# Moving the slot-row load of an expert step from the sync engine's queue to ScalarE's

**Trace summary.** The page is one execution under the profiler, slowest core; times in us unless marked ns, Lnnn a source line. Parts: engine busy times, 40 slices in busy tenths (PEclk is TensorE's granted clock), DMA queues, the critical chain, the costliest instruction groups (busy, mean ns, idle before and its releaser), DMA issues. The chain is left out here.

```text
span 5915.8 us, 97422 instructions
## 1 busy us (share of the span) xinstructions
PE 5261.3 (89%) x32604; PEld 4342.3 (73%) x32604; DVE 3513.0 (59%) x5756; ACT 2828.8 (48%) x4652; POOL 2391.7 (40%) x1925
## 2 busy tenths in 40 slices
PE   6988898998998999889899899879999999999865
PEld 3766776776776777667677677758888888888854
DVE  4556556556655756655655565556666666666642
ACT  2334344433433434434444343436666666666642
POOL 2332442433433334143343333323555655555630
PEclk9999999999999999999999999989999999999986
DMA  5863334324424424332432442324444444443349
GB/s 168 246 210 103 123 109 131 117 80 153 145 79 139 142 84 142 106 129 92 137 116 72 154 137 84 129 89 148 152 153 158 151 158 153 156 153 121 113 149 398
DMA packets 515723, 824.99 MB, mean 139 GB/s; under 512 B 52518, under 2 KB 375653, under 8 KB 513249
## 3 DMA queue, kind: packets, MB, share of 16 engines
q1 hardware_dynamic: 459360, 699.58, 35.9%
q0 software_dynamic: 38528, 86.65, 4.4%
q10 hardware_dynamic: 17408, 33.56, 1.5%
HBM read 509.95 MB, written 329.54 MB: 142 GB/s over the span
## 5 line engine op out<-in xcount | busy, mean ns | idle before, releaser
L574 POOL TENSOR_TENSOR toep<-dwt,pwt 128x512 f32<-128x512 f32 x512 | 685.5, 1345 | 978.1 <-PE V L729 944.9
L1474 PE MATMUL H<-rowt,w 128*128 128x512 f32 (+1 forms) x3456 | 818.7, 396 | 93.9 <-ACT hid L1545 70.5
L1474 PEld LDWEIGHTS H<-rowt,w 128*128 128x128 f32 x3456 | 642.9, 197 | 249.2 <-ACT hid L1545 85.9
L1488 PE MATMUL Y<-w,hid 128*128 128x256 f32 x6528 | 786.5, 280 | 1.9 <-DVE val L1597 1.9
L1488 PEld LDWEIGHTS Y<-w,hid 128*128 128x128 f32 x6528 | 773.6, 188 | 2.1 <-DVE w L1573 2.1
L674 PE MATMUL G<-xn,wq 128*128 128x512 f32 x1536 | 690.2, 605 | 31.7 <-DVE grid L1095 14.8
L729 PE MATMUL V<-conv_hi_a,toep_hi_a 128*128 128x256 f32 x2048 | 621.5, 303 | 87.7 <-issue 87.7
L729 PE MATMUL V<-conv_in,toep_hi_a 128*128 128x256 f32 x2048 | 596.1, 291 | 0.0
L674 PEld LDWEIGHTS G<-xn,wq 128*128 128x128 f32 x1536 | 289.5, 193 | 386.0 <-issue 332.1
L729 PEld LDWEIGHTS V<-conv_hi_a,toep_hi_a 128*128 128x128 f32 x2048 | 395.6, 193 | 119.0 <-issue 118.5
L1432 POOL TENSOR_TENSOR res<-res,val 128x1024 f32<-128x1024 f32 (+1 forms) x72 | 291.6, 4050 | 380.3 <-DVE val L1582 378.5
(11 more groups left out here) (221 smaller groups left out, 11414.4 us busy)
## 6 DMA issues: line engine op xcount, KB each, us to landing
spill<-grid SPq DMA_DIRECT2D x192, 578.0 KB, 2.8
conv_in<-spill SPq DMA_DIRECT2D x384, 289.0 KB, 4.2
w1s<-in_w SPq DMA_DIRECT2D x72, 1024.0 KB
w2s<-in_w SPq DMA_DIRECT2D x72, 1024.0 KB, 5.6
xt<-in_x SPq DMA_DIRECT2D x128, 512.0 KB, 3.5
slots<-q SPq DMA_DIRECT2D x81, 536.0 KB, 9.5
rows<-slots SPq DMA_DIRECT2D x64, 536.0 KB, 3.6
q_rows<-qe SPq DMA_DIRECT2D x128, 256.0 KB, 2.6
```

The costliest lines, as they stand in the source:

```text
L574: nc.gpsimd.tensor_tensor(matrices(n // 2)[0][:, n % 2, :, :].rearrange("p q (c s) -> p q c s", c=8), dwt[:, t_ % 2, g, :].rearrange("p (q ...
L1474: last = mm(Hb[f % 4][:, 0:128 * nj], w1[par][hw][:, k, 128 * f:128 * f + 128], rowt[par][hx][:, k, 0:128 * nj], start=k + hw + hx == 0, s ...
L1488: last = mm(Yb[i][:, at:at + 256], hid[par][hh][:, f, 128 * j:128 * j + 128], w2[par][hw][:, f, :], start=f + hh + hw == 0, stop=f + hh == FT)
```

**Old kernel.**

| | before |
|---|---|
| time, median of 3 (lowest to highest) | 5913.53 us (5910.84 to 5923.66) |
| profiled execution | 5917.65 us, span 5915.8 us |
| mean granted TensorE clock | 0.959 of full |
| TensorE matmul busy | 5261.3 us (89%) |
| VectorE busy | 3513.0 us (59%) |
| ScalarE busy | 2828.8 us (48%) |
| GpSimd busy | 2391.7 us (40%) |
| TensorE busy in 4200 to 5400 us (experts) | 1157.5 us of 1200 |

**Task.**

```python
# x (8, 256, 64, 64) -> 32768 tokens of 256; 8 experts of capacity 5120
def ffn(h, gate_w, gate_b, w1, b1, w2, b2):
    ...
    idx = argmax(probs)                   # one expert for each token
    kept = pos < C                        # its place in the expert's buffer
    buf = zeros((E, C, D)).at[idx, pos_safe].set(x, mode='drop')
    hmid = relu(einsum('ecd,edf->ecf', buf, w1) + b1[:, None, :])     # D 256, F 1024
    ybuf = einsum('ecf,efd->ecd', hmid, w2) + b2[:, None, :]
    y_tok = ybuf[idx, pos_g] * (prb * kept)[:, None]
    return nan_to_num(y_tok)
...
t = t + ffn(layer_norm(t), ...)
```

**Change tried.** The function that loads slot rows moves out of the sync engine's block and takes the engine that issues it. The first two row loads stay on the sync engine. In the steps, the row load of block m+2 is now issued by ScalarE, as the last thing of its step, behind its splits of w1 (block m+1) and w2 (block m), with the same three waits. The sync engine's step holds the w1 and the w2 load alone.

```diff
--- before.py
+++ after.py
@@ -1361,46 +1361,45 @@
 
             return q * 64 if not isinstance(q, int) else 64 * min(q, QUADS // 2) + 32 * max(q - QUADS // 2, 0)
 
+        def listed(eng, kind, m, four=True):
+
+            cell = keep[0:1, kind, m:m + 1] if isinstance(m, int) else keep[0:1, kind, bass.ds(m, 1)]
+            return eng.value_load(cell, min_val=0, max_val=(NE - 1, NE * NSB if four else 2 * NE * NSB)[kind])
+
+        def load_rows(eng, m, par, nj):
+            hold(eng, r_full[1], m + 1)
+            hold(eng, exp_done, m + 1)
+            hold(eng, picked, m + 1)
+            eng.dma_start(rows[par][:, 0:nj, :], D["slots"][bass.ds(listed(eng, 1, m, nj == 4) * (128 * nj), 128 * nj), :]
+                         .rearrange("(p j) d -> p j d", j=nj))\
+                .then_inc(rows_in[par], 16)
+
         @block.sync
         def _(sp):
             sp.dma_start(ident[:, :], D["con"][:, CON["ident"][0]:CON["ident"][1]]).then_inc(id_in, 16)
 
-            def listed(kind, m, four=True):
-                cell = keep[0:1, kind, m:m + 1] if isinstance(m, int) else keep[0:1, kind, bass.ds(m, 1)]
-                return sp.value_load(cell, min_val=0, max_val=(NE - 1, NE * NSB if four else 2 * NE * NSB)[kind])
-
             def load_w1(m, par):
                 hold(sp, w1_lo, m + 1)
-                e = bass.ds(listed(0, m), 1)
+                e = bass.ds(listed(sp, 0, m), 1)
                 sp.dma_start(w1s[:, :, :], D["w1"][e, :, :].rearrange("o (k p) f -> p (o k) f", p=128)).then_inc(w1_in, 16)
                 sp.dma_start(b1[par][:, :], D["b1"][e, :, :].rearrange("o p f -> p (o f)")).then_inc(w1_in, 16)
 
             def load_w2(m, par):
                 hold(sp, w2_lo, m + 1)
                 hold(sp, y_out[1], m + 1)
-                e = bass.ds(listed(0, m), 1)
+                e = bass.ds(listed(sp, 0, m), 1)
                 sp.dma_start(w2s[:, :, :], D["w2"][e, :, :].rearrange("o (k p) d -> p (o k) d", p=128)).then_inc(w2_in, 16)
                 sp.dma_start(b2[par][:, :], D["b2"][e, :].to_broadcast([128, CH])).then_inc(w2_in, 16)
 
-            def load_rows(m, par, nj):
-                hold(sp, r_full[1], m + 1)
-                hold(sp, exp_done, m + 1)
-                hold(sp, picked, m + 1)
-                sp.dma_start(rows[par][:, 0:nj, :], D["slots"][bass.ds(listed(1, m, nj == 4) * (128 * nj), 128 * nj), :]
-                             .rearrange("(p j) d -> p j d", j=nj))\
-                    .then_inc(rows_in[par], 16)
-
             load_w1(0, 0)
-            load_rows(0, 0, 4)
-            load_rows(1, 1, 4)
+            load_rows(sp, 0, 0, 4)
+            load_rows(sp, 1, 1, 4)
 
             def step(n, q, four):
                 par = four % 2
                 m = 2 * q + par
                 if is_block(n, 1):
                     load_w1(m + 1, 1 - par)
-                if is_block(n, 2):
-                    load_rows(m + 2, par, tiles(n, 2))
                 if is_block(n, 0):
                     load_w2(m, par)
 
@@ -1554,6 +1553,8 @@
                     high(m + 1, 1 - par, 0)
                 if is_block(n, 0):
                     high(m, par, 1)
+                if is_block(n, 2):
+                    load_rows(act, m + 2, par, tiles(n, 2))
 
             steps(act, step)
 
```

**Predicted.** TensorE was taken to set the expert stage's pace, idling mostly for ScalarE, itself late for w2s. Gains of 57 + 5 + 5 = 67 us, 63 counted, took 5913.5 to about 5850 us, range 5825 to 5882.

**After the run.** The kernel now needs 1.5% less time.

| | before | after |
|---|---|---|
| time, median of 4 | 5913.69 us | 5828.07 us (5817.97 to 5832.71) |
| ratio, 95% interval | | 0.985 (0.9834 to 0.9865) |
| span of the profiled execution | 5915.8 us | 5824.0 us |
| first to last transpose of slot rows | 1704.1 us | 1608.3 us |
| TensorE busy in 4200 to 5400 us | 1157.5 of 1200 us | 1200.0 of 1200 us |

The last two rows measure the expert stage alone: its span on the trace got 95.8 us shorter. What lies ahead of it is untouched by the change and came out 4.9 us longer in this profiled execution; in the eight kernels of this document, all with the same mixer, the first transpose starts between 3982.5 and 4009.6 us.

What follows compares the result with a forecast made beforehand.

Steps and rivals of the forecast that it cites:

- ScalarE late for w2, TensorE idle for it: Expert stage before the change: ScalarE idles 472.1 us before its 72 w2s splits, TensorE 57.1 us before 512-wide H products.
- w2s issued some 15 us earlier: Sync engine's step: the w2s load follows the w1 load directly, some 15 us earlier than behind the row load.
- ScalarE seldom waits for pick, and pays for the issue from its slack: End of ScalarE's step: pick already there; issuing rows adds 1 to 1.5 us, from 3.57 us of waiting for TensorE.
- The sum: Expert stage gain: 57 + 5 + 5 = 67 us, of which 63 counted, so 5913.5 becomes about 5850 us.
- some 5 us beside the recorded idle time, because a broken run loses time around the gap: Full steps, around gaps before H: broken runs of products lose further time, some 5 us gained (an estimate).
- Only 5 of the 36.8 us of idle time in the half steps go, since ScalarE is close to its limit there: Eight half blocks, before 256-wide H: ScalarE has about 15 us of work a step, so only some 5 us go.
- Nearly all of the 57.1 us of idle time ahead of H in the full steps goes: Full steps, before the 512-wide H products: nearly all of TensorE's 57.1 us of idle time goes.
- The strongest way to a slower kernel: GpSimd's scatters land later, pick over 6 us later, ScalarE stalls TensorE in most steps: 5940 us; slower overall had 0.04.

**Why the forecast had the mechanism right and the size too small.**

The forecast was 5850 us, 5825 to 5882; measured were 5828.07 us, a ratio of 0.985 (0.9834 to 0.9865), so 85.6 us gained where 63.5 were forecast, at the very edge of the range.

**Main cause.** In the kernel before, the w2 load stood in the sync engine's queue behind a row load that waits until GpSimd has made pick. (Pick is the copy of the token numbers out of the slot rows; a split writes the high half of the float32 weights; H is the product with w1, which ScalarE turns into `hid` and so empties; a full step is one of the 64 blocks of 512 slots, a half step one of the 8 of 256.) So w2 landed late, ScalarE split it late, and the first H tiles of the next block were emptied too late for TensorE, which has four banks for eight tiles and stops 5.77 us into H. In the kernel before, the 29 full steps with a gap inside H are those whose first hid ended 5.96 us or more behind the start of H; in the 33 without one it ended after 5.84 us or less. The change takes the row load out of that place. ScalarE's idle time ahead of its w2 splits fell from 472.1 to 0.1 us, TensorE became busy for 1200.0 of 1200 us where it had been for 1157.5, and the expert stage took 1608.3 instead of 1704.1 us from first to last slot transpose. That the place is the cause, and not the engine, is shown by the row load put back on the sync engine behind w2: 1607.2 us. That lateness is what costs is shown from both sides: with pick made earlier and the row load left where it was, the stage took 1604.2 us; with the row load on ScalarE and w2 made to wait for pick and 2 us more, 1679.0 us in the profiled execution, so 70.7 of the 95.8 us came back, and the whole kernel took 5908.6 us, 0.9987 (0.9969 to 1.0006) of before. The w2 load was still less late there, 8.8 us from pick to its split against 10.3, and 14 full steps had a gap against 29.

**ScalarE late for w2, TensorE idle for it: right.** The forecast read it from the idle times ahead of the w2 splits and ahead of H, and both went away.

**w2s issued some 15 us earlier: right.** It went from 3.3 to 17.6 us ahead of the next H, 14.3 us earlier.

**ScalarE seldom waits for pick, and pays for the issue from its slack: right in the full steps, wrong in the half steps.** In one full step pick was done at 4716.34 us, the w2 split ended at 4717.43, and the next ScalarE instruction started 0.2 us behind it. Over the 64 full steps such idle time came to 32.5 us, 0.5 us a step and 1.86 us at most, where 1 to 1.5 us a step was assumed; pick ended behind the split in 8 of them, by 0.17 us at most. In the step shown ScalarE then stood idle 4.63 us for TensorE, and with the w2 split done twice, 1.9 us more work a step, the stage took 1609.9 us, so the slack is real. In four of the half steps pick came later than ScalarE's splits, and the row load held ScalarE for 8.10, 5.22, 4.16 and 2.03 us. TensorE stood idle 6.3 us for hid in the half steps, and not at all for it there with the row load back on the sync engine behind w2.

**The sum: too small; this is the step that failed.** It was 57 us of idle time in the full steps, 5 us beside it and 5 us in the half steps, 67 us, of which 63 were counted. The stage gained 96.3 us by its rows: 49.0, 29.0 and 18.3 us for the three terms. The term "some 5 us beside the recorded idle time, because a broken run loses time around the gap" was the most mis-sized one, 5 us forecast and 29.0 measured; the half steps follow below. The H products got 31.5 us shorter in busy time (818.7 to 787.2 us), 29.0 us of it in the full steps. The timeline of before shows 29 full steps with a gap ahead of the second half of H. Behind 16 of them, with gaps of 0.24 to 1.56 us, the half took 5.86 us instead of 5.60: 0.26 us each. Behind the other 13, with gaps of 1.75 to 3.89 us, it took 7.16 to 8.29 us, together 96.6 us against 13 x 5.86 = 76.2: 20.4 us more. In five of those 13 stretches, read one by one, the granted clock is 0.68 to 0.80, thus partly at the lower of the two levels, 1.2 GHz instead of 2.4; in the kernel after it is 1.00 from 4200 to 5400 us. So 20.4 us went to the clock and 29 x 0.26 = 7.5 us to the break itself: 27.9 of the 29.0 us. Only the second kind was in the estimate. By the Trainium skill, page "TensorE: Matmul & The Clock Gate", Part 1, the gated clock is the default and the engine's activity releases it; the slow halves, each behind a stop of the engine, agree with that. A gap of a given length did not settle it, though: with w2 made to wait for pick and 2 us more, halves behind gaps of up to 2.62 us kept the full clock (1.00) and one behind a gap of 2.36 us had 0.77.

**Only 5 of the 36.8 us of idle time in the half steps go, since ScalarE is close to its limit there: too small.** Their idle time fell from 36.8 to 21.0 us and their products by 2.5 us, 18.3 us in all. I had summed ScalarE's work in a half step and taken it for its limit, though part of the time was the late w2 there too: with w2 waiting for pick, 37.6 us of idle time were there again, and 24.2 of them ended on hid.

**Nearly all of the 57.1 us of idle time ahead of H in the full steps goes: right, but for 8.1.** What is left ends on VectorE's w and rowt at the start of the stage, which the trace of before had as well (5.6 and 2.1 us) and should have been taken off.

**The strongest way to a slower kernel, that w2 delays GpSimd's scatters and so pick by over 6 us, until ScalarE, held by pick, stalls TensorE.** Part of it happened: GpSimd's wait for them in one step grew from 2.44 to 4.77 us, and pick, which started 5.0 us behind the start of the step's transposes before, started 7.4 us behind it (medians of the full steps). That is about 2.4 us, not 6, and ScalarE's slack takes it up in the full steps. In the half steps it does not: there the stall came about as described, 6.3 us of it in all.

**A wrong theory on the way.** I expected that w2 waiting for pick, with the rows still on ScalarE, would bring back nearly the whole loss. It brought 14 us of 96. Another 6.5 us stand behind the last transpose. The loss grows by steps, not by the microsecond: 0.7 us more of lateness cost 3.6 us in the stage, 1.4 us more another 53 us.

**The stage against the whole.** The stage gained 95.8 us and the medians 85.6 us. Of the 10.2 us between them, 4.9 are the stretch ahead of the stage, where the code is the same, and 0.9 go the other way behind the last transpose (225.0 and 224.1 us). The other 6.2 us are that the profiled execution of the kernel before took 5917.65 us, 4.0 above its median, and that of the kernel after 5825.83 us, 2.2 below. That the 4.9 us are mere variation between executions was not tested.

**What to carry to other kernels.**

An engine issues its loads in the order of its program, so a load that waits for a slow engine holds up all behind it: put the loads that nothing holds, and that are needed first, ahead. On a compute engine such a load holds up the engine's own work as well (here ScalarE for 8.10 us in one half step); placed at the end of the sync engine's step instead, it left the stage at 1607.2 us against 1608.3. Whether that costs anything is decided by a limit: compare when the late product is ready with the moment when the pacing engine runs out of free banks. When TensorE is the pacing engine, price a gap by the busy time of the products behind it as well as by the gap, since here a gap of 1.75 us was followed by 1.55 us of slower products, though where w2 was made to wait for pick and 2 us more, one of 2.62 us was not.

**What the hardware showed beyond that.**

VectorE's low split of w2 took 4246 ns on average after the change and 2506 ns before, about 4.49 us in almost all steps after and 2.29 us in most before; the equal split of w1 took 2285 ns in both. The rows fit VectorE and GpSimd taking turns. In 61 full steps after the change, GpSimd's add, its sum of `res` and `val`, started while the w1 split ran, took about 4.31 us and ended 2.25 to 2.27 us behind it, and the w2 split, started while the add ran, took 4.48 to 4.50 us and ended 2.13 to 2.16 us behind the add. In a half step in which the add came only afterwards, at 5514.14 us, it took 2.33 us, and the two splits, directly one behind the other, took 2.28 us each (5507.32, 5509.53). So each of the two seems to wait until the other's instruction is done; this was read from the rows and not tested. It did not hold TensorE up in the full steps, where its idle time ahead of H was 8.1 us in all.
